# An early-fusion transformer on one core: patch embedding with all patches resident, and two steps of the second attention in another order

### What does this kernel compute?

```
h = concat([patches(x) @ Wp.T + b + pos, txt], axis=1)        # 16 images, 64 + 77 = 141 positions of 256
h = h + attention0(layernorm(h))                              # 8 heads of 64, cosine scores
h = h + mixture_of_experts(layernorm(h))                      # 8 experts, the best 2 of each row
h = h + attention1(layernorm(h))                              # 16 heads of 16, rope, softmax
h = h + routed_heads(layernorm(h))                            # 16 heads, each takes its best image per position
```

### Which lines change?

In the first stage the patches have four places of two tiles each (`pt_places`), and all four loads of 768 KB are issued at the start without waiting. Positions and `h0s` move to another buffer. The products of the 8 tiles take 4 PSUM banks in turn. SP, not ACT, stores the rows, and loads a group of `h` back as soon as the tiles and text rows that it needs are stored: the first group after tile 2 (issued behind the store of tile 3), with the remaining row vectors behind it. DVE forms the statistics of the first group between tile 4 and tile 5. The weights' low part comes after tile 7, and PE waits for it later. The text is copied in two parts. In the second attention `scores_rest(b)` stands ahead of `select1(b - 1)` on PE, and `keep_vT(b)` ahead of `exp1(b, 2)` on ACT.

```diff
-        pt = view(work, 0, 2, PK, P)
-        posb = view(work, 1536, D)
-        h0s = view(work, 1792, 2, D)
+        pt_places = (view(work, 0, 2, PK, P), *(view(work, 4912 + 1536 * n, 2, PK, P) for n in range(3)))
+        posb = view(wexp, 6400, D)
+        h0s = view(wexp, 6656, 2, D)
...
-            with sp.Fori(0, IMAGES // 4) as i:
+            sp.dma_start(wtok_sb, w_tok).then_inc(S("pt_ld0"), 16)
+            for n in range(IMAGES // 4):
+                sp.dma_start(pt_places[n].rearrange("p o k n -> p o (k n)"), patches[2 * n:2 * n + 2, :, :, :].rearrange("o p k n -> p o (k n)")).then_inc(S(f"pt_ld{n}"), 16)
+                if n == 0:
+                    sp.dma_start(posb, pos_table).then_inc(S("tables_ld"), 16)
+                    sp.dma_start(rowv[:, 0, :], row_vectors[:, 0, :]).then_inc(S("tables_ld"), 16)
+
+            def load_group(g, tiles):
                 for s in range(2):
...
+                    sp.wait_ge(S(f"tok_st{s}"), 32 * ((tiles + 1 - s) // 2))
                 sp.dma_start(h[:, g * GT:(g + 1) * GT, :], h0_d[g * GT * P:(g + 1) * GT * P, :].rearrange("(t p) d -> p t d", p=P)).then_inc(S(f"h_ld{g}"), 16)
+
+            for t in range(IMAGES // 2):
+                sp.wait_ge(S("tok_ready"), t + 1)
+                for r in range(2):
+                    sp.dma_start(h0_img[2 * t + r, 0:PATCHES, :], h0s[64 * r:64 * r + 64, t % 2, :]).then_inc(S(f"tok_st{t % 2}"), 16)
+                if t == 3:
+                    sp.wait_ge(S("h0_st"), 16)
+                    load_group(0, 3)
+                    sp.dma_start(rowv[:, 1:5, :], row_vectors[:, 1:5, :]).then_inc(S("h_ld0"), 16)
+                if t == 6:
+                    sp.wait_ge(S("h0_st"), 48)
+                    load_group(1, 6)
+            load_group(2, IMAGES // 2)
...
-                exp1(b, s, 2)
                 if not first:
                     keep_vT(b)
+                exp1(b, s, 2)
...
+            def keep_tok(t):
+                dve.wait_ge(S("tok_ps"), t + 1)
+                if t >= 2:
+                    dve.wait_ge(S(f"tok_st{t % 2}"), 32 * (t // 2))
+                nc.vector.tensor_tensor(h0s[:, t % 2, :], psum[:, t % 4, 0:D], posb, ALU.add).then_inc(S("tok_ready"), 1)
+
+            for t in range(5):
+                keep_tok(t)
...
             norm_group(0)
             for t in range(2):
                 normed(xn[:, t, :], t).then_inc(S("xn_ready"), 1)
+            for t in range(5, IMAGES // 2):
+                keep_tok(t)
+            dve.wait_ge(S("act_did"), W0_HIGH)
+            step(nc.vector.tensor_tensor(f32r(w0low), wqkv_sb, w0high, ALU.subtract))
...
+            for t in range(IMAGES // 2):
+                if t % 2 == 0:
+                    pe.wait_ge(S(f"pt_ld{t // 2}"), 32 if t == 0 else 16)
+                if t >= 4:
+                    pe.wait_ge(S("tok_ready"), t - 3)
+                for k in range(PK):
+                    m = nc.tensor.matmul(psum[:, t % 4, 0:D], pt_places[t // 2][:, t % 2, k, :], wtok_sb[:, k, :], start=(k == 0), stop=(k == PK - 1))
+                m.then_inc(S("tok_ps"), 1)
...
                 transpose1(b, s, 1, first)
+                scores_rest(b, s)
                 if not first:
                     pe.wait_ge(S("wT_ready"), 6 * b + 3)
                     select1(b - 1, 1 - s)
-                scores_rest(b, s)
                 if not last:
                     scores1(b + 1, 1 - s, 0)
```

More of the change, by code:

```diff
@@ L574, in _ @@
         def _(act):
-            act.wait_ge(S("pt_ld1"), 16)
-            act.dma_start(h0_img[:, PATCHES:SEQ, :], txt).then_inc(S("h0_st"), 16)
+            act.wait_ge(S("pt_ld0"), 32)
+            act.dma_start(h0_img[0:GT, PATCHES:SEQ, :], txt[0:GT, :, :]).then_inc(S("h0_st"), 16)
+            act.dma_start(const[:, :], constants).then_inc(S("w0_ld"), 16)
+            act.dma_start(wqkv_sb, w_qkv0).then_inc(S("w0_ld"), 16)
+            act.wait_ge(S("h0_st"), 16)
+            act.dma_start(h0_img[GT:IMAGES, PATCHES:SEQ, :], txt[GT:IMAGES, :, :]).then_inc(S("h0_st"), 16)
             act.wait_ge(S("pool_did"), FILLS)
             act.dma_start(h0_d[IMAGES * SEQ:ROWS, :], zeros[0:ROWS - IMAGES * SEQ, :]).then_inc(S("h0_st"), 16)
[L580 to L591, removed]
             act.sem_inc(S("xT_ready"), 2)
@@ L974, in normed @@
                 return nc.vector.tensor_scalar(out_, h[:, t, :], mv[:, t, 0:1], rstd[:, ds(t, 1)], ALU.subtract, ALU.mult)
-            dve.wait_ge(S("tables_ld"), 48)
+            dve.wait_ge(S("tables_ld"), 32)
             step(nc.vector.tensor_tensor(posb, posb, rowv[:, 0, :], ALU.add))
[L979 to L991, removed]
+            def keep_tok(t):
[5 more added lines that the diff above has]
+                keep_tok(t)
             def norm_group(g):
-                dve.wait_ge(S(f"h_ld{g}"), 16)
+                dve.wait_ge(S(f"h_ld{g}"), 16 if g else 32)
                 for t in range(g * GT, (g + 1) * GT):
@@ L1002, in _ @@
                 normed(xn[:, t, :], t).then_inc(S("xn_ready"), 1)
+            for t in range(5, IMAGES // 2):
+                keep_tok(t)
+            dve.wait_ge(S("act_did"), W0_HIGH)
+            step(nc.vector.tensor_tensor(f32r(w0low), wqkv_sb, w0high, ALU.subtract))
+            dve.sem_inc(S("dve_did"), 1)
             dve.sem_inc(S("qkn_ready"), 2)
@@ L1546, in _ @@
         def _(pe):
-            pe.sem_inc(S("tok_ps"), 2)
-            pe.wait_ge(S("tables_ld"), 48)
-            with pe.Fori(0, IMAGES // 4) as i:
-                for s in range(2):
-                    t = 2 * i + s
-                    pe.wait_ge(S(f"pt_ld{s}"), 16 * (i + 1))
-                    pe.wait_ge(S("tok_ready"), t + 1)
-                    for k in range(PK):
-                        m = nc.tensor.matmul(psum[:, s, 0:D], pt[:, s, k, :], wtok_sb[:, k, :], start=(k == 0), stop=(k == PK - 1))
-                    m.then_inc(S("tok_ps"), 1)
+            for t in range(IMAGES // 2):
[6 more added lines that the diff above has]
+                m.then_inc(S("tok_ps"), 1)
             pe.wait_ge(S("w0_ld"), 32)
-            pe.wait_ge(S("dve_did"), DID["w0low_ready"])
-            pe.wait_ge(S("tok_ready"), IMAGES // 2 + 2)
+            pe.wait_ge(S("tok_ready"), IMAGES // 2)
             pe.sem_inc(S("qkT_ps"), 4)
@@ L1580, in qkv_tile @@
                 pe.wait_ge(S("xTl_ready"), t + 3)
+                if first:
+                    pe.wait_ge(S("dve_did"), DID["w0low_ready"])
                 if not last:
```

10 lines of the change are left out of this document (removed).

### What did one profiled run look like?

One profiled execution on the slowest core, in us unless ns is written; L12 is line 12 of the kernel. 1 busy time (PEld: TensorE's weight loads), 2 busy tenths in 40 slices (PEclk: granted clock), 3 DMA queues, 4 the chain that ended last, 5 costly groups with the idle time before them and its releaser, 6 DMA issues.

```text
span 1227.2 us, 22643 instructions
## 1 busy us (share of the span) xinstructions
PE 1030.3 (84%) x7328; PEld 818.8 (67%) x7328; DVE 667.8 (54%) x1579; ACT 424.2 (35%) x884; POOL 328.2 (27%) x238
## 2 busy tenths in 40 slices
PE   5489979887279999999999995897889898685765
PEld 4368867776268888888888884554566565464643
DVE  0366636776734444444444443895656666554555
ACT  0245555663012222221212221454544545353314
POOL 0000000221542632543606002704333433312104
PEclk8799989998589999999999998998887989796977
DMA  6401144321265323144220001531101101020243
GB/s 239 149 38 48 51 141 151 98 95 40 86 169 185 119 64 142 45 145 147 65 95 27 31 22 57 172 110 45 28 26 34 30 26 28 21 78 27 63 164 113
DMA packets 68699, 104.84 MB, mean 85 GB/s; under 512 B 15141, under 2 KB 53637, under 8 KB 66285
## 3 DMA queue, kind: packets, MB, share of 16 engines
q1 hardware_dynamic: 44941, 52.13, 13.9%
q0 software_dynamic: 5904, 34.61, 7.9%
q10 hardware_dynamic: 17776, 17.04, 4.1%
HBM read 74.60 MB, written 30.41 MB: 86 GB/s over the span
## 4 chain that ended last, share of the span: by engine, by line
PE 66%; DVE 15%; issue 6%; ACT 4%; DMA 4%; ACTq 1%; POOL 1%; DVEq 0%; SPq 0%; POOLq 0%
PE psum L1733 19%; PE psum L1748 10%; PE psum L1589 6%; PE psum L1821 4%; PE psum L1741 3%; PE psum L1846 2%; PE psum L1653 2%; DMA work<-in_patches 2%; PE psum L1874 2%; PE psum L1859 2%; PE psum L1556 1%; ACTq L840 1%; PE psum L1884 1%; PE psum L1957 1%; PE psum L1899 1%
## 5 line engine op out<-in xcount | busy, mean ns | idle before, releaser
L1235 DVE TENSOR_TENSOR work<-work,psum 128x512 f32<-128x512 f32 x86 | 59.1, 688 | 218.4 <-ACT work L724 218.4
L1733 PE MATMUL psum<-w_high,xT_high 128*128 x344 | 139.4, 405 | 1.1 <-DVE xT_low L1229 1.1
L1733 PE MATMUL psum<-w_low,xT_high 128*128 x344 | 135.2, 393 | 0.0
L1733 PE MATMUL psum<-w_high,xT_low 128*128 x344 | 134.7, 391 | 0.0
L724 ACT ACTIVATE work<-psum 128x512 f32<-128x512 f32 x86 | 51.6, 600 | 206.8 <-PE psum L1733 206.8
L1748 PE MATMUL psum<-w_high,hidT_high 128*128 x344 | 103.6, 301 | 0.6 <-DVE hidT_low L1242 0.6
L1748 PE MATMUL psum<-w_high,hidT_low 128*128 x344 | 96.0, 279 | 0.0
L1748 PE MATMUL psum<-w_low,hidT_high 128*128 x344 | 96.0, 279 | 0.0
L522 POOL TENSOR_TENSOR w_low<-big,w_high 128x6144 fp32r<-128x6144 f32 x7 | 94.2, 13463 | 0.6
L520 POOL CAST w_high<-big 128x6144 fp32r<-128x6144 f32 x7 | 37.3, 5324 | 187.9 <-PE psum L1748 177.0
L1733 PEld LDWEIGHTS psum<-w_low,xT_high 128*128 128x128 f32 x344 | 64.8, 188 | 14.8
(11 more groups left out here) (293 smaller groups left out, 2288.9 us busy)
## 6 DMA issues: line engine op xcount, KB each, us to landing
big<-in_w_gu POOLq DMA_DIRECT2D x7, 2048.0 KB, 8.9
work<-v_scratch SPq DMA_DIRECT2D x32, 256.0 KB
big<-in_w_down POOLq DMA_DIRECT2D x7, 1024.0 KB, 11.5
work<-slot_in_scratch SPq DMA_DIRECT2D x43, 128.0 KB, 2.1
slot_out_scratch<-work ACTq DMA_DIRECT2D x43, 128.0 KB, 1.7
v_scratch<-work SPq DMA_DIRECT2D x18, 256.0 KB, 2.0
work<-in_rope SPq DMA_DIRECT2D x18, 192.0 KB, 2.4
work<-in_patches SPq DMA_DIRECT2D x8, 384.0 KB, 4.4
```

What stands on the lines that cost most here:

```text
L1235: nc.vector.tensor_tensor(hid[:, s, :], sil[:, s, :], psum[:, 2 * s + 1, :], ALU.mult).then_inc(S("hid_ready"), 1)
L1733: m = nc.tensor.matmul(psum[:, 2 * half + a, :], f32r(x_[:, s, k, :]), f32r(w_[:, ds(at + k * 2 * F + a * F + half * 512, 512)]), start=(k ...
```

### How fast was the old version?

| | |
|---|---|
| median of 3 runs | 1230.02 us (1228.55 to 1238.34) |
| the profiled execution, its own time | 1229.3 us |
| its span in the trace | 1227.2 us, 2.1 us less than its time |
| mean granted clock of TensorE | 0.909 of full speed |
| busy share of the span | PE 84%, DVE 54%, ACT 35%, POOL 27% |
| chain that ended last | PE 66%, DVE 15%, issue 6%, ACT 4%, DMA 4% |

### What was expected?

Bounds: patch loads and a serial chain up to `low_x0T` in the first stage, three PE waits per turn in the second attention. 1229.3 - 14.5 - 31 = 1183.8, given as 1184 us; forecast's own range 1178 to 1191, range given 1175 to 1203.

### Did it help?

| | before | after |
|---|---|---|
| median of 4 runs each | 1231.72 us (1228.55 to 1238.34) | 1196.38 us (1188.37 to 1199.35) |
| the profiled execution, its own time | 1229.3 us | 1193.71 us |
| mean granted clock of TensorE | 0.909 | 0.928 |

What follows compares the result with a forecast made beforehand.

Steps and rivals of the forecast that it cites:

- the prediction's own signs of being wrong: `keep_vT` ending PE's wait, idle time at `transpose_rest`, clock under 0.95, or DVE idle for an `h0s` store over 3 us.
- the landing of the first store: First stage: tile 0's store, issued at 12.2 us, lands at 20.2, taking 8.0 us as the slowest earlier store did.
- The reason that I gave for the 8.0: First stage: the first store stands behind three places' patches on SP's queue, and DMA engines take one queue in ring order.
- 2.11 us each: Second attention: saving in each of 15 turns, from a mean of 13.55 us to 11.44, together 31 us at full clock.
- It is 0.48 us early: the wait is gone.: Second attention: `keep_vT` ends at 916.91, before `select1` could start at 917.39, removing PE's 1.29 us wait.
- the fourth rival: Second attention: `keep_vT` still late behind `store_rest` on ACT, each 0.1 us costing 1.5 in all; inside the forecast's range.
- whether its keys would be ready in time: Second attention: POOL's keys, complete 8.6 us after `select1`, were wanted one whole turn after it, so there is room.
- POOL's long addition, which stays: Second attention: it lengthens the last turn, 18.50 us, and is why the saving was rounded down to 31 us.
- Everything between the stages as long as before: Sign of being right: stretches between the first stage and the second attention keep their length in the changed profile.
- The first, a clock that keeps falling: Second attention: at a clock of 0.88 turns take 12.6 us and the saving is 14 us: 1201 us; chance 0.15.
- The second: First stage: stores on SP's queue each land at 8 us, leaving a 3.7 us gain: 1195 us; chance 0.08.
- The third: Second attention: the denser loop gets a low clock; at 0.60 turns take 16.4 us, 1258 us in all; chance 0.02.

Runs made afterwards that it cites:

- the first kernel of the experiments: The changed kernel with both steps of the second attention undone, so only the first stage is changed: 1221.04 us, ratio 0.9918 to the kernel before.

### Why was the prediction right, and where it was 12 us short?

Both gains are where the prediction put them, and the range held the time. The waits for patches and at `transpose_rest` are gone, and the one at `select1` fell from 1.29 us to 0.32. Two of the prediction's own signs of being wrong turned up all the same: `keep_vT` still ends PE's wait at `select1`, and DVE stood still for the first store until 24.2 us, 6.2 us after PE was through with tile 2, where the prediction's own steps have 3.2. Each stands for a term put too low, and neither cost enough to leave the range. The forecast was 12 us too low; in the profiled execution it is 1193.7 - 1183.8 = 9.9 us. By its own steps:

| step | forecast | measured |
|---|---|---|
| PE's matmuls of the first stage | 7.0 to 31.4 us | 6.96 to 30.95 |
| tile 0's store issued, both halves | 12.2 | 13.6 |
| tile 0's store landed | 20.2 | 24.2 |
| load of group 0 issued | 23.8 | 27.4 |
| statistics | 30.4 | 33.3 |
| tile 7 added | 38.6 | 40.8 |
| `low_x0T` | 42.0 | 44.4 |
| a regular turn | 11.44 | 11.69 |
| PE's work in it | 11.04 | 10.82 |
| waits at `select1`, `transpose_rest`, `values_rest` | 0, 0, 0.40 | 0.32, 0, 0.54 |
| granted clock in the turns | near 1.00 | 1.00 |

**First stage: 12.1 us instead of 14.5.** The chain was laid out rightly, store by store; the term that was mis-sized is the landing of the first store. I took the slowest of the earlier trace rows, 8.0 us; it took 10.61. It was also issued 1.4 us later than laid out, mostly since PE's first tile took 5.50 us and not 4.6. Of these 4 us 2.4 are left at `low_x0T`, since the two landings behind it took 2.05 us and not 2.6 each, and the loads 5.9 and not 6.6. The reason that I gave for the 8.0 holds for a part only: in the kernel before, the slow stores went out on ACT's queue, behind ACT's own text and weights; here the store goes out on SP's, and ACT's bulk still held it. The trace agrees with ring order in the Trainium skill ("DMA: Bandwidth & Descriptors", "Queues, rings and completion order") by the 1.2 to 2 us that the store won when the patches moved behind it. The same section says that each DMA engine takes turns between the queues, a packet at a time, and the shares above agree with that: a store waits for the bulk of another engine's queue too, and this was the larger part (10.61 us with it, at most 3.4 without).

**Second attention: 26.8 us instead of 31.** 13 regular turns gained 24.8 us, where 2.11 us each makes 27.4; the last long turn gained 0.5 and the last turn 0.8, not 2.1 each; 0.8 came ahead of the first `select1`. In the regular turns one step failed: "It is 0.48 us early: the wait is gone." I took the start of ACT's `store_rest` from the old turn, 914.74 - 912.74 = 2.00 us after `scores1(b, 2)`; in the new one it is 909.05 - 906.50 = 2.55. This is the fourth rival, `keep_vT` behind `store_rest`, by another cause: issuing did not take longer, it began later, as DVE's last multiply was held. Taking that multiply away brought turns of 11.08 us, under the forecast of 11.44, as PE's work was 10.55 us there and not 11.04. The place was to be seen before: with `select1` later in PE's turn, everything from `select1` to `divide_rest` is shorter (the multiply comes 8.3 us after `select1` instead of 9.7), while POOL's product ends 9.0 to 9.5 us after it in both, but for the one turn named above. The margin of 0.45 us in the trace of before was smaller than the shift. I asked of POOL only whether its keys would be ready in time.

The last long turn is another step, "POOL's long addition, which stays", for which I took off 0.65 us. The same hold sets the length of that turn, and the trace of before had it already, 4.23 us long:

```profile
1045.76 9.92 POOL L557 TENSOR_TENSOR h<-h,rowv 128x4608 f32<-128x4608 f32 x1
...
1051.51 4.23 DVE L1356 TENSOR_TENSOR wexp<-wexp 104x32 f32<-104x32 f32 x1
```

The multiply ended within 0.1 us of the addition, at 1055.7. The addition starts 5.8 us after `select1` before and 5.9 after, and the multiply ends with it in both, so the turn lost only 0.5 us.

One part of the hit is luck. Of the 2.11 us a turn, 0.42 is the step from the mean of 13.55 us to the 13.13 of a turn at the full clock, 6.3 us of the 31. The full clock came, but in the first kernel of the experiments, with the old order, the turns fell to 13.15 us as well: most of this part did not need the two steps.

**Between the stages: 3.4 us lost.** "Everything between the stages as long as before" failed from the end of the first attention to the experts. The windows of that stretch, before and after:

```profile
281.90:346.40 64.50, 28.35 (x228) 23.09 (x224) 43.28 (x144) 10.87 (x21) 22.94 (x22) 0.65 0.20 67
```

```profile
269.10:337.00 67.90, 31.82 (x229) 25.79 (x225) 43.51 (x144) 10.91 (x21) 23.54 (x22) 0.63 0.19 64
```

The same matmuls took 3.5 us more of PE's time at a lower clock, and no other engine's work grew by more than 0.6 us. The time of such stretches changed from one kernel's profile to another's without a change in their code: in the 13 profiles this one took 63.1 to 64.5 us in eight and 66.7 to 68.0 in five, and the first attention's projections took 109.9 to 113.8 us at clocks of 0.97 to 0.92. Kernels with the earlier start are among both groups, so the earlier start alone does not cost the 3.4 us. Why the clock falls in one and not in the other stays open.

**The rivals.** The first, a clock that keeps falling, is excluded for the profiled execution: 1.00 in all 13 turns. What the Trainium skill says of brief idling ("TensorE: Matmul & The Clock Gate", "A second HAM failure mode: psum-queue depth-cycling") is not borne out in these turns, in which PE was idle for 0.9 us each (151.93 - 140.31 us in 13). The second was right in its direction for one store and wrong for the others, 2.05 us for the two that count in the chain. The third has nothing for it.

### What carries over to other kernels?

After a reorder, lay out anew which operations of DVE and POOL will stand beside each other, with the margin in us from the trace, also where neither engine is near its limit. Here a small operation of DVE at the head of a chain was better fed from PSUM, as POOL worked beside it. And before a store is priced by the transfers of its own queue, look at what the other queues move at that moment: here delaying that traffic only handed the delay to the next store, while more places to store from took DVE's wait away.

### What did the runs show of the hardware?

DVE's multiply of two SBUF operands, 104x32, took 0.19 us by itself and, when it met a POOL operation, stood until that was over: 0.84 to 1.24 us in 11 of the 12 turns from 853.54 to 993.79 us, 7.59 us beside the addition of 9.91 us, 4.23 us beside the same addition in the kernel before. A multiplication of 104x2 by a constant, from SBUF to SBUF (0.17 us by itself), was held 3.92 us. Beside the same POOL work the sum of 104x256 (0.59 us), the reciprocal (0.17) and all operations that read PSUM (0.42, 0.61 for two) were as long as ever. The Trainium skill says in "SBUF — State Buffer", section "SBUF: two separate sides", that DVE and GpSimd share one pair of SBUF ports, and that a DVE operation in a two-port mode, or one with two SBUF inputs beside a GpSimd operation that reads SBUF, and the GpSimd operation hold it in turn and whole, the other standing still; the ends within 0.06 us of each other agree. I had not looked for it, since the counts on the profile's page show both engines far from busy.

A 64 KB store took 2.0 us with only its own queue's stores in flight. It took 6.7 to 11.7 us while another queue's transfers held 57 to 62% of the DMA engines' time and its own queue's 11 to 36%.
